# The second cross-attention's K product on 258 columns of context instead of 288

**Trace summary.** How to read it: one execution, slowest core, us unless ns; L and a number is a source line. 1 busy time by engine, 2 the same in 40 slices (tenths; PEclk the granted TensorE clock), 3 DMA queues, 4 the chain that set the end, 5 groups by cost and what they waited for, 6 DMA issues and landing times. The chain is left out here.

```text
span 2694.8 us, 101556 instructions
## 1 busy us (share of the span) xinstructions
PE 2499.5 (93%) x44320; PEld 1961.0 (73%) x44320; DVE 1799.5 (67%) x3823; ACT 1221.6 (45%) x2700; POOL 798.1 (30%) x696
## 2 busy tenths in 40 slices
PE   7999999999978958999996899999997999999997
PEld 6888888888845545666664777777775888888885
DVE  5777677767657672111113888988887788888876
ACT  5555555555534432222223666666664323232322
POOL 3222222222222112333333434433321332332331
PEclk9999999999988958999998999999998999999998
DMA  5334333333222131111112777777774000000000
GB/s 195 106 102 110 101 104 103 108 103 106 74 59 87 45 150 34 44 44 42 42 43 94 216 214 212 211 212 210 204 205 148 2 3 3 10 10 10 10 11 25
DMA packets 154328, 256.90 MB, mean 95 GB/s; under 512 B 24344, under 2 KB 102300, under 8 KB 144672
## 3 DMA queue, kind: packets, MB, share of 16 engines
q1 hardware_dynamic: 147072, 233.62, 29.6%
q0 software_dynamic: 6816, 16.79, 2.0%
HBM read 149.78 MB, written 57.80 MB: 77 GB/s over the span
## 5 line engine op out<-in xcount | busy, mean ns | idle before, releaser
L819 POOL TENSOR_TENSOR ctxT_x_lo<-ctx_in_x,ctxT_x_hi 128x514 fp32r<-128x514 f32 x256 | 308.3, 1204 | 835.9 <-ACT ctxT_x_hi L625 835.9
L647 ACT ACTIVATE prob_x<-ps_score_x,neg_max_x 128x257 f32<-128x257 f32 x1024 | 402.6, 479 | 234.1 <-DVE neg_max_x L686 234.1
L686 DVE TENSOR_REDUCE neg_max_x<-ps_score_x 128x2 f32<-128x514 f32 x512 | 328.9, 683 | 105.7 <-PE ps_score_x L536 105.6
L547 PE MATMUL ps_v_x<-v_wide_x,probT_x 128*32 128x68 f32 x18432 | 335.5, 224 | 21.7 <-issue 18.9
L547 PEld LDWEIGHTS ps_v_x<-v_wide_x,probT_x 128*32 128x32 f32 x18432 | 289.1, 109 | 91.3 <-issue 74.2
L710 DVE STREAM_TRANSPOSE probT_x<-prob_x 128x1152 f32<-128x1152 f32 x256 | 345.9, 1352 | 0.0
L2119 POOL TENSOR_TENSOR rot_s<-turned_s,swapped_s 128x512 f32<-128x512 f32 x128 | 164.2, 1295 | 305.0 <-DVE swapped_s L2043 261.7
L1657 DVE TENSOR_TENSOR hid_moe<-ps_up_moe,silu_moe 128x512 f32<-128x512 f32 x71 | 49.1, 692 | 254.0 <-PE ps_up_moe L1469 254.0
L638 ACT ACTIVATE kT_x<-ps_x,bias_k 128x257 f32<-128x257 f32 x256 | 121.9, 476 | 184.7 <-PE ps_x L223 184.6
L536 PE MATMUL ps_score_x<-kT_x,q_x 32*64 32x257 f32 x4096 | 177.4, 403 | 20.5 <-ACT prob_x L647 17.6
L223 PE MATMUL ps_x<-ctxT_x_hi,w_q_x_hi 128*128 128x288 f32 x512 | 168.0, 328 | 17.2 <-POOL ctxT_x_lo L819 15.2
(11 more groups left out here) (241 smaller groups left out, 5740.7 us busy)
## 6 DMA issues: line engine op xcount, KB each, us to landing
ctx_in_x<-ctx SPq DMA_DIRECT2D x64, 1028.0 KB, 5.7
v_wide_x<-v_x SPq DMA_DIRECT2D x512, 76.5 KB, 2.1
v_out_x<-v_x SPq DMA_DIRECT2D x128, 306.0 KB, 3.1
v_wide_x<-v_out_x SPq DMA_DIRECT2D x512, 76.5 KB, 2.8
w_moe<-moe_experts SPq DMA_DIRECT2D x8, 1536.0 KB, 9.4
y_in_x<-y_out SPq DMA_DIRECT2D x16, 512.0 KB, 5.6
v_wide_s<-v_s SPq DMA_DIRECT2D x32, 136.0 KB, 2.5
X<-x SPq DMA_DIRECT2D x8, 512.0 KB, 10.2
```

The lines of the kernel that those rows point to most:

```text
L547: ins = pe.do.matmul(self.ps_v[r * T:(r + 1) * T, b % 2, :, :], self.probT[b % 3][:, r, n * T:(n + 1) * T], self.v_wide[b % 4][:, :, r, n, ...
L647: act.do.activation(self.prob[b % 3][:, r, 0:S], self.ps[:, r, 0:S], ACT.Exp, bias=self.neg_max[b % 2][:, r:r + 1]).then_inc(*s.exp.at(tag ...
L686: dve.do.tensor_reduce(self.neg_max[b % 2][:, r], self.ps[:, r, 0:S], AX_X, ALU.max, negate=True).then_inc(*s.neg_max.at(tag, b, half))
L819: pool.do.tensor_tensor(self.ctxT[b % 3].lo[:, :, 0:S], self.ctx_in[g % 2][:, :, j, :], self.ctxT[b % 3].hi[:, :, 0:S].bitcast(F32), ALU.s ...
```

**Timings so far.**

| | before |
|---|---|
| time, median of 3 (us) | 2686.45 (2684.2 to 2686.53) |
| profiled execution: time / span (us) | 2696.59 / 2694.8 |
| mean granted TensorE clock | 0.959 |
| busy us: PE / PE weight loads / DVE / ACT / POOL | 2499.5 / 1961.0 / 1799.5 / 1221.6 / 798.1 |
| DMA, mean GB/s over the span | 95 |

**Reference program.**

```python
# x: (128, 32, 256); ctx_1024: (128, 257, 256); 16 heads of 16
def _L1_xattn_ref(q, k, v, Wq, Wo):
    ...
    Q = _split(q @ Wq.T, N_HEADS)
    K = _split(k @ Wq.T, N_HEADS)
    V = _split(v @ Wq.T, N_HEADS)
    scores = jnp.einsum('bhqd,bhkd->bhqk', Q, K) / jnp.sqrt(jnp.asarray(d_k, Q.dtype))
    attn = jax.nn.softmax(scores, axis=-1)
    out = jnp.einsum('bhqk,bhkd->bhqd', attn, V)
    ...
    return out @ Wo.T
x = x + _L1_xattn_ref(_layernorm(x, axis=-1), ctx_1024, ctx_1024, L1_xattn_Wq, L1_xattn_Wo)
```

**Change tried.** In the second cross-attention the K product and its eviction take the widths that the first has, 258 and 257 columns. Columns 257 to 287 of the three `kT` tiles, which VectorE's transpose still reads, are set to zero once, at the stage's beginning; before, they were products of the context's zero columns, written with each batch.

```diff
@@ tensor, project_k
-            n = SP if self.v_is_k else S_EVEN
-            split_product(pe, bank[:, 0:n], lambda k: w["k"].part(k, m * P, (m + 1) * P),
-                          lambda k: self.ctxT[b % 3].pair(lambda t: t[:, k, 0:n]), KD).then_inc(*s.k_ps.at(tag, b, m))
+            split_product(pe, bank[:, 0:S_EVEN], lambda k: w["k"].part(k, m * P, (m + 1) * P),
+                          lambda k: self.ctxT[b % 3].pair(lambda t: t[:, k, 0:S_EVEN]), KD).then_inc(*s.k_ps.at(tag, b, m))
@@ scalar, k
-            n = SP if self.v_is_k else S
...
-                out, src = self.kT[b % 3][:, m, 0:n], banks["k", b, m][:, 0:n]
+                out, src = self.kT[b % 3][:, m, 0:S], banks["k", b, m][:, 0:S]
@@ vector
-        if not self.v_is_k:
+        if self.v_is_k:
+            for t in self.kT:
+                dve.do.memset(t[:, :, S:SP], 0.0)
+        else:
             for t in banks.tiles:
                 dve.do.memset(t[:, S_EVEN:SP], 0.0)
```

**After the run.** Run time stayed within half a per cent, down by 0.21%.

The changed kernel takes 2679.76 us (median of 20 runs, 2671.76 to 2686.38) against 2686.49 us for the kernel before in 20 runs beside it: 6.7 us less, a ratio of 0.9979 with a 95% interval of 0.9970 to 0.9988.

The account below looks back on a forecast made before the run. The prediction took TensorE and VectorE as limits that take turns in the second cross-attention. Of 20 us saved on TensorE, 11 come through: 2686.45 - 11 = 2675.5 us, 8 times in 10 between 2668 and 2682.5.

Parts of the forecast that it names:

- What a matmul saves: Second cross-attention, twelve K matmuls a batch: 0.013 us each at 258 columns, 0.156 us per batch, 20 us over 128 batches.
- How much of it an ordinary batch keeps: Two ordinary batches: TensorE saves 0.31 us, VectorE waits only 0.25 and then sets the pace, so a pair gives about 0.25.
- How many batches keep it: Second cross-attention: ten of sixteen batches give 0.14 us each, the others nothing; 1.4 us per sixteen, times eight, 11 us.
- That the layer norm batches give nothing: Where layer norm falls on VectorE (3.70 us in one block), it has no gap; faster TensorE only waits longer for exponentials.
- The rival, a lower clock: Longer TensorE waits behind VectorE cost 5% of the stage's clock, adding some 24 us: 2699 us; slower overall had 0.07.

Follow-up runs that it names:

- five pairs: K on 288 against 258 columns in kernels as they were, less transposed on VectorE, early eviction, layer norm and loads cut, additions moved; ordinary steps give 4.9 to 7.0 us.

**Why the prediction was right in its direction and high in its size.**

The forecast was 11 us less, from 20 us that TensorE would save; 6.7 us were measured (0.12% to 0.30%), inside the range given, 2.7 us from its upper end. A batch's time, below, runs from its scores on TensorE to those of the next.

**The main cause of the measured outcome.** Twelve K matmuls a batch start 0.120 us apart, not 0.133, and that shortens the stage in the six of each sixteen batches that make no layer norm and no projection besides, where TensorE sets the pace: 3.61 and 3.74 us became 3.46 and 3.57. Six batches at 0.155 us in eight groups make 7.4 us; the trace has 7.0 in them, the runs 6.7 in all. With the product alone put back to 288 columns, and the shorter eviction and the clears kept, the kernel took 2685.17 us against 2685.43 (ratio 1.0000, 0.9983 to 1.0017), and these batches were back at 3.61 and 3.74 us: nothing of the gain is left.

**What a matmul saves: right.** The forecast took 0.013 us a matmul from the same product at 258 columns in the first cross-attention, 0.156 us a batch. The trace after shows 1.20 us for ten steps from one matmul's start to the next, and TensorE's busy time fell by 22.3 us. The Trainium skill, page "TensorE: Matmul & The Clock Gate", section "Wait — 56ns, not 53.3ns?", puts the starts of matmuls back to back, at the 2.4 GHz clock, at columns over 2.4 GHz plus about 2.5 ns; by that 30 columns are 12.5 ns, an estimate that the trace bears out (13 ns). The same rule would make the distance itself 0.110 us, again an estimate; it is 0.120 us here, where each matmul has a weight load of its own, and the measured one holds for this kernel.

**How much of it an ordinary batch keeps: wrong by a little.** The forecast let a pair of batches keep about 0.25 of 0.31 us, because VectorE had only that much of a gap, and then added up 0.14 us a batch, 0.28 a pair. The pair went from 7.35 to 7.03 us, so all of it came through. VectorE's gap closed to nothing, yet it was not the limit: with a quarter of the transposed probabilities left out, the pair is the same 7.03 us.

**How many batches keep it: the step that failed.** The forecast took ten of sixteen batches, and did not name them; the stage got shorter by what about six give. To reach ten, the batches with an output or a query projection would have to keep it as well. The two with a query projection took 7.14 and 5.31 us before and 7.26 and 5.29 after. The first of them has the output projection too, and begins it as soon as one bank of PSUM, the memory that TensorE writes to, is free: ScalarE has to copy K's first half out of it, and does that behind four exponentials. So a K that is ready sooner waits. In the four groups of seven with 7.26 us or more and such a wait of 0.20 us, VectorE's row maximum, on which the exponentials wait, began 0.98 us after the scores and not 0.80: in the third group it followed without a gap on VectorE's work for the batch before, where at the old width VectorE had waited 0.40 us for the scores. In two of the others it began after 0.80 us, and the batch took 7.12 and 7.13. With the first half copied out ahead of the fourth exponential the two batches took 7.00 and 4.98 us against 7.13 and 5.13 at the old width, so that they passed the saving on. The third, an output projection alone, went from 5.53 to 5.50 us, and with the new order to 5.38 or 5.40 in the three groups of seven in which nothing else delayed its K product.

**That the layer norm batches give nothing: right in sum; the reason given, VectorE's load: shown for one kind of batch, open for the others.** The stretch of seven batches from the residual's sum to the end of layer norm went from 257.8 to 254.6 us in that one trace, but took 254.7 with the product alone put back to 288 columns, and over five pairs of kernels it was 2.3 us longer with 258 columns on average. Its first batch, which has no layer norm, did fall, from 3.72 to 3.58 us in all five pairs; what it gave did not show in the seven together. In one batch of the stretch the forecast's mechanism is plain: it is 4.01 us long at either width because its end waits for the last exponential, and that wait grew from 0.33 to 0.47 us. The exponentials are late there because VectorE first does its part of splitting layer norm's rows into a high and a low part (0.69 us): with that part cut to an eighth the batch took 3.61 us at 288 columns and 3.55 at 258. It is not VectorE's load as a whole: with less to transpose, which shortened the stretch to 244.3 us, the narrower K was still worth nothing in it (248.2 us), and the kernel with it took 2677.28 us against 2672.22 without. In the other batches several waits take turns. In the changed kernel TensorE stood still for 35.2 us in these batches, 11.0 of them ahead of the scores, waiting for exponentials, and 14.9 ahead of the weighing of V, which comes back by way of DRAM; the profile names that transfer as what ended one of these ten waits and nothing for the others. How much of the saving each of them takes stays open.

**The rival, a lower clock: not seen at that size.** It would have taken 5% of the clock over the stage, and was put at 24 us; 5% of the loop's 574 us would be 29. In 400 us of the stage the granted clock went from 0.99 to 0.98, with TensorE busy 91% in place of 93%.

**What to carry to other kernels.**

Ask of every kind of step in a loop what ends last in it before a saving is multiplied by the number of steps: here one saving of 0.155 us a batch was kept whole in six of sixteen batches and became waiting in most of the others. Where two engines are close, taking work from the second at both sizes of the first shows whether it is the limit, provided that it is work on the path: leaving out transposes that stand behind the row maximum changed nothing in the batch of 4.01 us, and cutting the split that stands ahead of it let part of the saving through. A wait for a PSUM bank can come from the order in which ScalarE copies banks out: with one copy moved ahead of the last exponential, two batches that had kept next to nothing of the saving kept 0.13 and 0.15 us.

**What the runs showed of the hardware.**

VectorE's scaling of 128x256 floats takes 0.407 us (median) and up to 1.98 us when GpSimd runs a 1.94 us instruction over SBUF beside it; with 32 columns in place of 256 it still took 1.93, and with that GpSimd instruction moved to other batches four scalings fell from 3.70 to 2.12 us. The Trainium skill, page "SBUF — State Buffer", section "Who interferes with whom", has GpSimd and VectorE's two-port modes exclude each other for a whole instruction; the trace agrees, in that the scaling of 32 columns ended 0.03 us after GpSimd's instruction.

The part of the program ahead of the stage, the same in both kernels, took 1475.1 us in one trace and 1467.4 in the other, a difference larger than the change. One profile against another can't size a change like this; those batches of a loop that repeat to 0.01 or 0.02 us in most groups can. The stretch with layer norm cannot: two kernels with the product on 288 columns had it at 257.8 and 254.7 us.
